# Routing each row to its two experts with indirect transfers, in place of computing all eight experts for every row

**Profiler page.** One profiled execution on the slowest core, in us unless ns is written; L12 is line 12 of the kernel. 1 busy time (PEld: TensorE's weight loads), 2 busy tenths in 40 slices (PEclk: granted clock), 3 DMA queues, 4 the chain that ended last, 5 costly groups with the idle time before them and its releaser, 6 DMA issues.

```text
span 874.4 us, 15179 instructions
## 1 busy us (share of the span) xinstructions
PE 790.2 (90%) x5440; PEld 466.0 (53%) x5440; DVE 667.8 (76%) x1020; ACT 553.2 (63%) x1063; POOL 373.9 (43%) x378
## 2 busy tenths in 40 slices
PE   5987799999999999999999987479999999999997
PEld 4553344444444444444444325467787787877875
DVE  5899588888888888888888805767777767677775
ACT  3940677777777777777777785555555555555553
POOL 5780131213312122121231345546676766766764
PEclk9995699999999999999999999669999999999998
DMA  6495510111101111011110000052222132131200
GB/s 221 153 316 186 183 38 4 40 40 41 39 3 40 40 40 40 3 40 40 40 39 3 3 2 1 0 97 68 62 70 72 48 84 71 61 72 63 69 25 12
DMA packets 33113, 53.98 MB, mean 62 GB/s; under 512 B 4768, under 2 KB 14496, under 8 KB 32544
## 3 DMA queue, kind: packets, MB, share of 16 engines
q1 hardware_dynamic: 31312, 50.48, 20.6%
q10 hardware_dynamic: 1744, 2.73, 0.9%
HBM read 37.34 MB, written 15.34 MB: 60 GB/s over the span
## 4 chain that ended last, share of the span: by engine, by line
PE 45%; POOL 21%; issue 13%; ACT 9%; DVE 9%; DMA 1%; POOLq 0%; DVEq 0%; ACTq 0%; SPq 0%
POOL gw_f L507 19%; PE ps L1033 15%; PE ps L1055 15%; PE ps L997 8%; ACT probs L595 6%; DVE neg L775 5%; PE ps L1003 2%; DMA x_sb<-in_x 1%; PE ps L960 1%; PE ps L1018 1%; PE ps L961 1%; ACT k L561 1%; ACT xn L630 1%; ACT g_hi L671 1%; PE ps L954 1%
## 5 line engine op out<-in xcount | busy, mean ns | idle before, releaser
L775 DVE TENSOR_REDUCE neg<-ps 128x2 f32<-128x1024 f32 (+3 forms) x320 | 344.8, 1115 | 57.8 <-PE ps L997 36.6
L595 ACT ACTIVATE probs<-ps 128x512 f32<-128x512 f32 (+2 forms) x640 | 320.5, 555 | 106.1 <-PE ps L1055 98.3
L441 POOL TENSOR_SCALAR_AFFINE_SELECT probs<-probs 128x512 f32<-128x512 f32 x128 | 81.2, 635 | 357.4 <-ACT probs L595 357.4
L507 POOL TENSOR_TENSOR gw_f<-g_f,wb 128x512 f32<-128x512 f32 x128 | 187.1, 1476 | 98.7 <-DVE g_f L887 98.6
L1055 PE MATMUL ps<-q,k 64*128 64x512 f32 (+3 forms) x768 | 154.7, 426 | 19.0 <-ACT probs L595 13.4
L1033 PE MATMUL ps<-probs,v_unit 128*32 128x512 f32 (+3 forms) x1536 | 165.8, 504 | 0.3 <-POOL probs L441 0.2
L892 DVE TENSOR_TENSOR g_lo<-gw_f,g_hi 128x512 fp32r<-128x512 f32 x128 | 115.6, 904 | 53.8 <-ACT g_hi L671 53.6
L1055 PEld LDWEIGHTS ps<-q,k 64*128 64x128 f32 x768 | 69.8, 188 | 146.7 <-ACT probs L595 132.6
L997 PE MATMUL ps<-k,q 64*128 64x512 f32 (+2 forms) x640 | 127.6, 429 | 7.6 <-DVE neg L775 7.3
L671 ACT ACTIVATE g_hi<-gw_f 128x512 fp32r<-128x512 f32 x128 | 80.7, 632 | 73.8 <-POOL gw_f L507 66.9
L667 ACT ACTIVATE s_f<-ps 128x512 f32<-128x512 f32 x128 | 75.8, 592 | 58.4 <-PE ps L1157 58.4
(11 more groups left out here) (115 smaller groups left out, 719.3 us busy)
## 6 DMA issues: line engine op xcount, KB each, us to landing
wb<-expert_w SPq DMA_DIRECT2D x64, 256.0 KB, 3.3
q<-q_split SPq DMA_DIRECT2D x64, 104.0 KB
k<-k_split SPq DMA_DIRECT2D x64, 96.0 KB
q_split<-qk_hi SPq DMA_DIRECT2D x16, 256.0 KB, 3.9
k_split<-qk_hi SPq DMA_DIRECT2D x16, 256.0 KB, 3.9
x_sb<-in_x SPq DMA_DIRECT2D x4, 512.0 KB, 4.5
q_split<-qk_lo SPq DMA_DIRECT2D x8, 256.0 KB, 3.9
k_split<-qk_lo SPq DMA_DIRECT2D x8, 256.0 KB, 4.0
```

The lines of the kernel that those rows point to most:

```text
L507: nc.gpsimd.tensor_tensor(gw_f[:, f % AHEAD, :], g_f[:, f % AHEAD, :], wb[:, f // 2, :], ALU.mult).then_inc(S["gw_done"], 1)
L595: nc.scalar.activation(probs[:, q % BUFS, heads[0]:heads[-1] + 1, off:], ps[:, at % SCORE_RING, 0:len(heads) * (CH - off)].rearrange("p (h ...
L775: nc.vector.tensor_reduce(dst, src, axis=X, op=ALU.max, negate=True).then_inc(S["emptied"], 1)
```

**Timings so far.**

| | before |
|---|---|
| median of 3 runs (lowest, highest) | 876.53 us (875.54, 878.31) |
| the profiled execution: time, span of the core | 876.46 us, 874.4 us |
| mean granted TensorE clock | 0.954 |
| busy share: PE, DVE, ACT, POOL | 90%, 76%, 63%, 43% |
| first matmul of the experts (`up`), start | 581.9 us |
| last matmul of `down`, start | 868.5 us |

**Computes.**

```python
TOP_K = 2; E = 8; I = 256; H = 128
h = _layernorm(x, axis=-1) * (1 + cb) + sb
router_logits = h @ wg.T
probs = softmax(router_logits)
topk_w, topk_idx = jax.lax.top_k(probs, TOP_K)
topk_w = topk_w / jnp.sum(topk_w, axis=-1, keepdims=True)
expert_w = sum(one_hot(topk_idx, E) * topk_w[..., None], axis=1)   # 6 of 8 are zero
h1 = einsum('th,eih->tei', h, w1)
h3 = einsum('th,eih->tei', h, w3)
y = einsum('tei,ehi->teh', silu(h1) * h3, w2)
x = x + gb * einsum('te,teh->th', expert_w, y)
```

**Patch.** The rows of the second normalisation are turned back to row layout and kept twice (`pay`: 128 features, the output row's number, the weight of the expert). For each batch, TensorE counts how many earlier rows chose each expert, VectorE makes of that a slot for each row and choice, and GpSimd sends 128 rows at a time with an indirect transfer to the expert's region in DRAM (64 transfers). Tables in SBUF give for each of 72 tiles (64 + 8 for unfilled ones) its first row and its expert. SP loads the tiles into a ring of TB = 8 buffers, two tiles make a pair, and the pair goes through `turn_tiles`, `up`, `turn_gates` and `down` with weights addressed by registers. GpSimd sends each tile's result to its rows in DRAM with an indirect transfer (72), which also gives the tile's buffers free. At the end the two results of every row are loaded, added, gated, added to x and stored. The split of the weights moves from the end of the attention to its units 2 to 13.

```diff
+REGION = B * L + P
+TILES = B * L * TOP // P + E
+PAIRS = TILES // 2
+TB = 8
...
@@ sync
-            with sp.Fori(0, NCH - 1) as i:
-                for e in range(E):
-                    sp.wait_ge(S["gw_done"], NF * i + (2 * e + 2))
-                    load_wb(i + 1, e)
-                store(i)
...
+            def load_tile(t, row):
+                k = t % TB
+                if t >= TB:
+                    sp.wait_ge(y_sent[k], 16 * (t // TB))
+                sp.dma_start(hs[:, k, :], slots[ds(row, P), :]).then_inc(tile_loaded[k], 16)
...
+            for t in range(TILES):
...
+                if t == 0:
+                    sp.wait_ge(S["empty_written"], 16 * (E + 1))
+                    sp.wait_ge(S["sent"], 16 * B * TOP * NB)
+                load_tile(t, at[t % LOADS])
+            for k in range(TB):
+                sp.wait_ge(y_sent[k], 16 * (TILES // TB))
...
+            for i in range(NCH):
+                sp.dma_start(y_tok[:, i], y_v[i]).then_inc(y_loaded[i], 16)
+            for i in range(NCH):
+                sp.wait_ge(S[("o_even", "o_odd")[i % 2]], i // 2 + 1)
+                sp.dma_start(out_v[:, CB * i:CB * (i + 1), :], o_sb[:, i % 2]).then_inc(out_written[i % 2], 16)
...
@@ gpsimd
-                    nc.gpsimd.tensor_tensor(gw_f[:, f % AHEAD, :], g_f[:, f % AHEAD, :], wb[:, f // 2, :], ALU.mult
-                                            ).then_inc(S["gw_done"], 1)
+            for b in range(B):
+                pool.wait_ge(S["slot_ready"], b + 1)
+                pool.wait_ge(S["place_chain"], PLACE_STEPS * (b + 1))
+                for j in range(NB):
...
+                    for k in range(TOP):
+                        nc.gpsimd.indirect_dma_start(
+                            slots, bass.IndirectOffsetOnAxis(ap=slot_of[:, b, k, j:j + 1], axis=0),
+                            pay[:, b, k, j, :], None).then_inc(S["sent"], 16)
+
+            for t in range(TILES):
+                k = t % TB
+                pool.wait_ge(S["y_evac"], t // 2 + 1)
+                nc.gpsimd.indirect_dma_start(
+                    y_dram, bass.IndirectOffsetOnAxis(ap=hs[:, k, ID:ID + 1].bitcast(I32), axis=0),
+                    y_sb[:, k, :], None).then_inc(y_sent[k], 16)
...
@@ scalar
+            for p in range(-2, PAIRS + 1):
+                if p + 2 < PAIRS:
+                    keep_h_hi(p + 2)
+                if 0 <= p + 1 < PAIRS:
+                    silu(p + 1)
+                if 0 <= p < PAIRS:
+                    keep_gt_hi(p)
+                if 0 <= p - 1:
+                    keep_y_part(p - 1)
...
@@ vector
+            for p in range(-2, PAIRS + 1):
+                if p + 2 < PAIRS:
+                    keep_h_lo(p + 2)
+                if 0 <= p + 1 < PAIRS:
+                    gate(p + 1)
+                if 0 <= p < PAIRS:
+                    keep_gt_lo(p)
+                if 0 <= p - 1:
+                    keep_y(p - 1)
+
+            dve.wait_ge(S["gb_kept"], 1)
+            for i in range(NCH):
+                rows = y_tok[:, i, :, 0, :]
+                dve.wait_ge(y_loaded[i], 16)
+                nc.vector.tensor_tensor(rows, rows, y_tok[:, i, :, 1, :], ALU.add).then_inc(S["sum_done"], 1)
...
+                nc.vector.tensor_tensor(rows, rows, gb_rows[:, i // 2].unsqueeze(1).broadcast_to([P, CB, D]), ALU.mult
+                                        ).then_inc(S["scaled_done"], 1)
...
+                nc.vector.tensor_tensor(o_sb[:, i % 2], rows, x_sb[:, CB * i:CB * (i + 1), :], ALU.add
+                                        ).then_inc(S[("o_even", "o_odd")[i % 2]], 1)
...
@@ tensor
+            def turn_tiles(p):
+                for t in (2 * p, 2 * p + 1):
+                    pe.wait_ge(tile_loaded[t % TB], 16 * (t // TB + 1))
...
+                for t in (2 * p, 2 * p + 1):
+                    last = tp(ps[:, 0, t % 2 * P:(t % 2 + 1) * P], hs[:, t % TB, 0:D], identf[:])
+                last.then_inc(S["ht_mm"], 1)
+
+            def up(p, experts):
+                pe.wait_ge(S["hlo_done"], p + 1)
...
+                for t in range(2):
+                    bank, w = ps[:, 1 + 2 * (p % 2) + t, :], ds(experts[t] * 2, 2 * I)
+                    hi, lo = h_hi[:, p % 2, t, :], h_lo[:, p % 2, t, :]
+                    mm(bank, hi, w_hi[:, w], start=True, stop=False)
+                    mm(bank, lo, w_hi[:, w], start=False, stop=False)
+                    last = mm(bank, hi, w_lo[:, w], start=False, stop=True)
+                last.then_inc(S["up_mm"], 1)
...
+            def down(p, experts):
+                pe.wait_ge(S["gtlo_done"], p + 1)
...
+                for t in range(2):
+                    bank = ps[:, 7, 2 * t * D:2 * (t + 1) * D]
+                    for f in range(2):
+                        at, w = (2 * t + f) * P, experts[t] * 2 + (W2 + f * 2 * D)
+                        mm(bank, gt_hi[:, p % 2, at:at + P], w_lo[:, ds(w, 2 * D)], start=f == 0, stop=False,
+                           skip_group_check=True)
+                        last = mm(bank[:, 0:D], gt_lo[:, p % 2, at:at + P], w_lo[:, ds(w, D)], start=False, stop=f == 1,
+                                  skip_group_check=True)
+                last.then_inc(S["y_mm"], 1)
...
+            for p in range(-2, PAIRS + 1):
...
+                if p + 2 < PAIRS:
+                    turn_tiles(p + 2)
+                if 0 <= p + 1 < PAIRS:
+                    up(p + 1, [experts[2 * (p + 1) + t] for t in range(2)])
+                if 0 <= p < PAIRS:
+                    turn_gates(p)
+                if 0 <= p - 1:
+                    down(p - 1, [experts[2 * (p - 1) + t] for t in range(2)])
```

More of the change, by code:

```diff
@@ L36 @@
 UNITS = B * NH // G
-NF = E * I // P
+TOP = 2
 HR = P // G
@@ L250, in build @@
         neg_loaded = [sem(f"neg_loaded{c}") for c in range(2)]
-        wb_loaded = [sem(f"wb_loaded{e}") for e in range(E)]
+        tile_loaded = [sem(f"tile_loaded{k}") for k in range(TB)]
+        y_sent = [sem(f"y_sent{k}") for k in range(TB)]
+        y_loaded = [sem(f"y_loaded{i}") for i in range(NCH)]
         scratch_written = [sem(f"scratch_written{b}") for b in range(B)]
-        out_written = sem("out_written")
+        out_written = [sem(f"out_written{k}") for k in range(2)]
         x_v = x.rearrange("b (n p) d -> p b n d", p=P)
@@ L391, in _ @@
+            for k in range(2):
+                sp.wait_ge(out_written[k], 16 * (NCH // 2))
         @block.gpsimd
@@ L479, in _ @@
+                if 2 <= u < 10:
+                    (weight_hi, weight_lo)[u % 2]((u - 2) // 2)
+                if 10 <= u < 14:
+                    (down_weight_hi, down_weight_lo)[u % 2]((u - 10) // 2)
                 mask_diagonals(u, 1)
             pool.wait_ge(S["emptied"], len(PLACE))
[L483 to L488, removed]
@@ L490, in _ @@
-            weight_lo(1, w3_hi, w3_lo, 3)
-            for b in range(3):
+            for b in range(B):
                 rstd_of(pool, b, B + b + 1)
                 shift_of(pool, B + b)
[L494 to L506, removed]
-                    nc.gpsimd.tensor_tensor(gw_f[:, f % AHEAD, :], g_f[:, f % AHEAD, :], wb[:, f // 2, :], ALU.mult
-                                            ).then_inc(S["gw_done"], 1)
+            pool.wait_ge(S["ids_set"], 1)
@@ L518, in _ @@
             nc.scalar.activation(silu_c[:], c_sb[:], ACT.Silu).then_inc(S["silu_c_done"], 1)
-            for dst, src in ((mask_f[:], mask_up), (halves[:], half_rows), (wg_sb[:], wgT), (beforej[:], before)):
+            for dst, src in ((mask_f[:], mask_up), (halves[:], half_rows), (wg_sb[:], wgT), (beforej[:], before),
+                             (sums_f[:], sums), (row_ids_sb[:], row_ids), (steps_sb[:], steps), (tile_no[:], tile_steps)):
                 act.dma_start(dst, src).then_inc(S["w_loaded"], 16)
@@ L673, in chunk @@
-            def chunk(i, last=False):
-                for f in range(NF):
-                    if f + SPLIT_AHEAD < NF:
-                        keep_hi(i, f + SPLIT_AHEAD)
-                    elif not last:
-                        keep_hi(i + 1, f + SPLIT_AHEAD - NF)
-                    if f + AHEAD < NF:
-                        silu(i, f + AHEAD)
-                    elif not last:
-                        silu(i + 1, f + AHEAD - NF)
-            for f in range(AHEAD):
-                silu(0, f)
@@ L686, in _, with keep_h_hi @@
-            for f in range(SPLIT_AHEAD):
-                keep_hi(0, f)
-            with act.Fori(0, NCH - 1) as i:
-                chunk(i)
-            chunk(NCH - 1, last=True)
+            act.wait_ge(S["gb_mm"], 1)
+            nc.scalar.activation(gb_rows[:].rearrange("p b d -> p (b d)"), ps[:, 3, :], ACT.Copy).then_inc(S["gb_kept"], 1)
+            def keep_h_hi(p):
+                act.wait_ge(S["ht_mm"], p + 1)
+                if p >= 2:
+                    act.wait_ge(S["up_mm"], p - 1)
+                nc.scalar.activation(h_hi[:, p % 2].rearrange("p t s -> p (t s)"), ps[:, 0, 0:2 * P], ACT.Copy
```

(195 more changed lines are left out.)

308 lines of the change are left out of this document (181 added, 127 removed).

**Estimate beforehand.** The buffer ring's round trip, paid by nearly every pair, was taken to bound the experts' loop. First tile loaded at 637 us, plus 408 for the loop and 24 behind it, gave about 1069; predicted 1065 us, range 985 to 1160.

**After the run.** New time over old: 1.263, so slower.

| | before | after |
|---|---|---|
| median | 876.61 us | 1106.57 us (1105.71 to 1109.98) |
| ratio to before, 95% interval | | 1.263 [1.259, 1.266] |
| span of the profiled execution | 874.4 us | 1108.2 us |
| mean granted TensorE clock | 0.954 | 0.785 |

What follows compares the result with a forecast made beforehand.

Steps and rivals of the forecast that it cites:

- the start of the loop: Ahead of the experts' loop: 64 sends from about 562 us, so first tile loaded near 637 us instead of 582.
- the ring of eight buffers: Experts' loop: four pairs of buffers, so nothing overlaps and 33 of 36 pairs pay a whole round trip, 396 us.
- The iteration: One pair in the experts' loop: transposes, `up`, silu, gates, low split, sends, landing and load, about 12 us with hand-overs.
- the six `up` matmuls: TensorE in one iteration of the experts' loop: 0.23 us each, 1.4 us together.
- the path through silu, gates and low split: After `up` in each iteration: silu 0.6 us, both gates 0.75, low split 0.7.
- The transfers' share: In each iteration: two indirect sends at 1.1 us each, their landing and the next load at 2.5 us each.
- The price of a send: Indirect send on GpSimd, priced by no row: estimated 1.1 us, with half a microsecond to two thought possible.
- an iteration is still 9 us without GpSimd's time: Experts' loop: without any GpSimd time an iteration was still put at 9 us, against about 12 with it.
- The clock is a follower: Loop with extra matmuls: clock over 0.9, round trip stays, iteration 9 to 10.3 us, time 1010 to 1050 us.
- the price of 64 sends in a row: Ahead of the loop: 64 sends on GpSimd at 1.1 us each, 70 us.
- The end: Behind the loop: 8 chunks of three VectorE passes of 0.7 us, a load and a store, 24 us.
- loads that run ahead: Case against slower: iteration at VectorE's and ScalarE's 2.5 to 3 us, end at 770 us; faster had chance 0.05.

**Why the prediction was right, and where its sum was off.**

**Outcome.** The kernel became slower by 26% (876.6 to 1106.6 us); 1065 us were forecast, with 985 to 1160 as the range. The direction and the mechanism were right; the sum was about 40 us short: 29 us at the start of the loop, 5 in the loop and 4 at the end.

**The main cause, the ring of eight buffers.** The prediction read from the diff that the turn of pair p+2 needs the buffers of pair p-2, and that the `down` of that pair is TensorE's last work in the iteration before, so that each pair pays a whole round trip (result evacuated, sent by an indirect transfer, next tile loaded). The trace shows it: 12.3 us from turn to turn, of which TensorE stands still for 6.6 us ahead of the next turn, while GpSimd is idle for 311 of 370 us and the DMA engines are at 8%. With twelve buffers in place of eight, and nothing else changed but the place of one output buffer, the experts' loop fell from 413 to 168 us and the kernel from 1106.6 to 865.5 us, 0.989 [0.986, 0.991] of before; with eighteen the loop was 146 us and the kernel took 837.4 us in a single run. So 241 us hang on four buffers, more than the whole loss of 230 us. The Trainium skill says in "Perfetto Trace Analysis", section "Optimization Strategy", that the same gap repeating on the engine that should be saturated "can mean there isn't enough SBUF/PSUM for the next tile to be allocated (buffer count, tile sizes)". The trace agrees: the gap of 6.6 us ahead of every turn went with the buffers.

**The iteration: 12 us forecast, 11.95 measured, by errors that cancel.** That the two agree so closely is luck, and with it that the loop took 413 us where 408 were forecast. The share of the engines was too small: the six `up` matmuls were taken at 0.23 us, the rate of the dense kernel, and took 0.43, for in this loop the granted clock is 0.64; and the path through silu, gates and low split, on which the sum was built, is that of every second iteration only. In the others TensorE's own work to the end of `down`, 5.7 us at the lower clock, ends last. The transfers' share was too large: 2.2 us for two sends, 2.5 us for their landing and 2.5 us for the load, against 2.21 us from the start of the send to its landing, 1.39 for the second tile behind the first, and 1.74 for the load. The prediction counted the landing from the end of GpSimd's work; the trace counts it from its start. The price of a send, 1.1 us, was a guess for which no run before had a row; it is 0.96 us. (That an iteration is still 9 us without GpSimd's time was summed a little low: the forecast's own terms leave 9.4 to 9.8.) The Trainium skill, "DMA: Bandwidth & Descriptors", section "Anatomy of one DMA — SWDGE (gpsimd) path", puts a fixed cost of about 2.0 us on a transfer from GpSimd, most of it until the write is acknowledged. The 2.2 us of the 64 KB sends agree with the total. 0.96 us of them are GpSimd's own instruction; how much of the other 1.25 us is the acknowledgement no run here shows.

**The clock is a follower.** With 24 extra matmuls, whose results nothing uses, ahead of each turn the granted clock was 0.98, `up` was back at 0.23 us, and the kernel still took 1061.3 us in a single run: 45 us less, not 230. An iteration then took 10.1 us, and two of 17 us, in which TensorE reads a table ahead of the extra matmuls, took back some 14 us of the gain.

**That the sends are indirect is a smaller part.** With plain stores from SyncE to consecutive rows in their place, which leaves out that results reach their own rows, the kernel took 1047.6 us in a single run, 59 us less; an iteration still took 10.2 us, with the round trip in it.

**The step that was off: the start of the loop, 637 us forecast, 666.5 measured.** Two terms make the 29 us. The prediction let the attention end when it did before; it ended 15.3 us later (546.8 in place of 531.5 us). The cause is the moved split of the weights: with only its twelve subtractions of 1.28 us left out, the attention ended at 529.1 us and the kernel took 1092.1 us. Beside each pair of them VectorE's small split of the row maxima took up to 1.2 us an instruction in place of 0.17, so that VectorE came late with what TensorE's next products wait for, and behind the first pairs TensorE then shows a lower granted clock (0.73 from 190 to 200 us and 0.83 from 250 to 260 us, where it was 1.00 before the change). Some 11 of the 15 us have come up by the end of the third pair. In four other runs with the same first part the attention ended at 542.4 to 543.3 us, so that the last 3 to 4 us are not the change's in every run. The diff said that the split moves to units 2 to 13, and the prediction priced only the gain at the old place. The other term is the price of 64 sends in a row, 1.1 us each: one takes 0.96 us and the gap behind it 0.30, so that they took 83 us in place of 70.

**The end: 24 us forecast, 28.4 measured.** SyncE issues the eight 512 KB loads of the results first, which takes it 7.2 us, and only then the first store, which lands after another 7.4 us; VectorE waits 4.5 us for the first load and 4.8 us for the buffer of that store. The forecast had one load and one store there, at the 3.1 and 2.3 us of smaller transfers.

**What the routing is worth once the ring is deep enough.** With twelve buffers the loop takes 168 us where the experts took 292 us with all eight computed. Almost all of this goes again for finding slots and sending (the loop starts at 661.5 us in place of 581.9) and for gathering the results (29 us), so that 1.1% is left. With eighteen buffers most pairs took 2.9 us, with TensorE busy all of the time from 690 to 700 us; the 2.5 to 3 us that the prediction gave for loads that run ahead were right in size, though it named VectorE and ScalarE. What then still stops TensorE are two waits of 7.7 us in which its queue reads the experts of the next 24 tiles. Of the sends, 56 us stand alone in the chain after the last slots are known. What the kernel would gain if they were spread or fewer wasn't tried.

**What to carry to other kernels.**

Before a ring of buffers is put into a loop, write down which iteration gives a buffer free and which needs it: if the last act of one is what the first act of the next waits for, the transfer's whole round trip is paid every time, however idle all engines are. The sign in a profile is a chain with transfers in it while every engine and the DMA share are low; the test is a deeper ring, and it costs one number and the room for the buffers. Work that moves to an engine with idle time must be priced where it lands too: 2.5 us in a row on GpSimd, which was a quarter busy there, made small instructions of VectorE seven times as long, and through them delayed TensorE, which sets the pace.

**What the runs showed of the hardware.**

- An indirect send of 128 rows of 512 or 520 bytes held GpSimd for 0.96 us (median), and back to back sends started 1.26 us apart. It landed 2.2 to 2.3 us after its start (medians), a plain store of the same 64 KB from SyncE after 1.5 to 1.6 us.
- TensorE's granted clock in a loop of 4.9 to 5.7 us of work and 6.6 to 6.8 us of waiting was 0.64 in the mean, with matmuls of 512 columns at 0.43 us beside others at 0.23 us (the levels of 1.2 and 2.4 GHz); extra matmuls in the wait brought it to 0.98.
- VectorE's instructions on 128x16 elements, 0.17 us long in the median before the change, took 1.15 to 1.20 us beside a GpSimd subtraction of 1.28 us.
- Reading 24 table entries into registers kept SyncE's queue from issuing loads for 7.7 us, and TensorE waited up to 7.7 us where its queue read as many.
